# Two mixture-of-experts blocks around an attention block on one core: the expert choice is written by another engine, and a loop of TensorE changes place

## The chip, the core and the metric

The kernel runs on one core of a Trainium2 chip. Its time is the device time of one execution in microseconds; a lower one is better. All shapes are fixed, all weights and inputs are f32 and start in the chip's main memory.

The engines are named as in the profile: PE is TensorE (PEld its weight loads), DVE is VectorE, ACT is ScalarE, POOL is GpSimd, SP is SyncE, which here only issues transfers. Each works off its own queue in order, and they wait for each other by counting semaphores.

## What is computed

The input has 2,048 tokens of 128 numbers. With `ln` the layer norm over a token's numbers:

```python
x = x + 0.5 * ffn(ln(x))
x = x + attn(ln(x))
x = x + 0.5 * ffn(ln(x))
```

`attn` is causal attention with 16 heads, 4 key-value heads and rotary positions on 8 sequences of 256 tokens. `ffn` is the same in both places, with the same weights; cut to what matters:

```python
scores = sigmoid(tokens @ router_w)                 # 64 experts in 8 groups
expert_mask = best 4 groups by their largest score
masked_scores = where(expert_mask, scores, 0.0)
topk_w, topk_idx = top_k(masked_scores, 8)
topk_w = topk_w / clip(topk_w.sum(-1), 1e-9) * 2.5
# each expert takes its first 64 tokens in token order; the rest are dropped
g, u = dispatch @ gate_w, dispatch @ up_w
expert_out = (silu(g) * u) @ down_w
output = sum over the chosen experts of expert_out * topk_w
output = output + (silu(tokens @ shared_gate_w) * (tokens @ shared_up_w)) @ shared_down_w
```

## The kernel before, in words

Tokens lie on the 128 partitions in 16 tiles. A feed-forward block `ffn(n)`, n = 0 or 1, is written once for each engine and runs in these stages.

**Router and choice.** TensorE computes the logits, ScalarE the sigmoid (line 778) in two halves of 8 tiles. VectorE's `choose(n)` works through each half: group maxima (line 975), the best groups (lines 977 to 983), scores outside them set to zero (line 984), the 8 largest scores of a token (line 993), and a copy `left` of the scores in which these 8 are replaced by -1 (line 996). Then `sel`, one where `left` is negative, is written in bf16 with the experts ahead of the tiles, so that neighbouring elements of a token lie 16 elements apart (line 998). Between the second half's masking and its largest scores VectorE also multiplies the shared expert's hidden values (line 990). After both halves come the sum of the chosen scores, its floor, inverse and factor (lines 1001 to 1004), and `wdense`, the weight of every token for every expert: scores masked by `left` < 0 (line 1007), then times the token's factor (line 1009). SyncE stores the normalised tokens and `wdense` as rows of a table in main memory (lines 303 and 305).

**Slots.** From `sel` TensorE forms running counts with a triangular matrix, eight products into two banks (line 484); ScalarE copies the two banks to `incl` (lines 784 and 785); TensorE adds up what lies before each row (line 490), and then the second pair of the shared expert's products (line 471). VectorE reads the result into `base` (line 1015) and derives one-hot slots from it, and TensorE, ScalarE and VectorE turn these, chunk by chunk, into the token number of each expert's slot (lines 501 to 505, 801, 1046, 1048).

**Experts.** There are 8 chunks of 8 experts. GpSimd gathers the table's rows by token number, four gathers a chunk (line 347, each chunk's first behind a wait on line 346). TensorE transposes them (line 521), multiplies by gate and up weights (line 534), transposes the hidden values (line 547) and multiplies by the down weights (line 558). VectorE weights the outputs and splits them with ScalarE into three bf16 parts `yw` (lines 1079 to 1116). `near_combine(c)` adds a chunk's outputs to the tokens of the first 6 tiles with one-hot matrices (line 571), two chunks behind the rest.

**Later tiles.** A slot's token can lie beyond the first 6 tiles only if an expert is rarely chosen. After the second last combining, TensorE reads the last tile in use into a register (line 598) and walks through a loop over the 5 pairs of later tiles with a condition ahead of each body (lines 599 and 600). VectorE has the same loop (line 1136), which ends with a small write at line 1151. SyncE stores tiles 6 to 15 of the result after that (line 334). In the profiled execution no product of line 604 took place.

**End of a block.** The last combining follows (line 608), ScalarE copies the two banks of sums (line 831), TensorE transposes them (line 612), VectorE adds them to `x` (line 1158). After the first block attention begins with statistics and normalisation on VectorE and transpositions on TensorE (line 429); after the second, SyncE stores tiles 0 to 5 (line 336).

In ScalarE's queue the order around the change is:

```python
for r in range(2):
    act.wait_ge(s_sgu, 2 * n + r + 1)
    nc.scalar.activation(hs[:, r, :], bank[r][:, :], ACT.Silu).then_inc(s_ssilu, 1)
act.wait_ge(s_inc, n + 1)
nc.scalar.copy(incl[:, 0:4, :], bank[4][:, :])
nc.scalar.copy(incl[:, 4:8, :], bank[5][:, :]).then_inc(s_incl, 1)
```

`step(...)` on VectorE lets the engine wait for the end of the instruction before it goes on.

Of the kernel before, what the change touches and what calls it, by code (L numbers as in the profile page):

```python
# [5 lines left out]
def macaron_block(nc, x_in, wq_in, wkv_in, wo_in, router_in, gu_in, down_in, sg_in, su_in, sd_in, const_in, out):  # L6
# [4 lines left out]
    ALU = mybir.AluOpType  # L11
    ACT = mybir.ActivationFunctionType
    AX = mybir.AxisListType.X

    P = 128
    B, T, C = x_in.shape
    TILES = B * T // P
# [5 lines left out]
    E, I, K, CAP = 64, 64, 8, 64  # L23
# [3 lines left out]
    CH = E * TILES // P  # L27
# [3 lines left out]
    FAST = 6  # L31
# [4 lines left out]
    with ctx:  # L36
# [3 lines left out]
        def sem(name):  # L40
            return ctx.enter_context(nc.semaphore(name))
# [10 lines left out]
        ident = piece(P)  # L52
# [46 lines left out]
        scores = sb("scores", [P, TILES, E])  # L99
# [5 lines left out]
        left = sb("left", [P, TILES, E])  # L105
# [77 lines left out]
        s_sc = sem("scores")  # L183
        s_sel = sem("selected")
# [237 lines left out]
        def _(pe):  # L422
# [9 lines left out]
            def ffn(n):  # L432
# [54 lines left out]
                last.then_inc(s_inc, 1)  # L487
# [108 lines left out]

                pe.wait_ge(s_far_i, n + 1)
# [9 lines left out]

                near_combine(CH - 1)
                for b in range(2):
                    pe.wait_ge(s_ncopy, 2 * n + b + 1)  # L610
                    for t in range(4 * b, min(4 * b + 4, FAST)):
                        last = nc.tensor.transpose(bank[2 * b][:, (t % 4) * P:(t % 4 + 1) * P],
                                                   near_sum[:, t * P:(t + 1) * P], ident)
                    last.then_inc(s_ntr, 1)
# [140 lines left out]
        def _(act):  # L755
# [13 lines left out]
            def ffn(n):  # L769
# [13 lines left out]
                act.wait_ge(s_inc, n + 1)  # L783
                nc.scalar.copy(incl[:, 0:4, :], bank[4][:, :])
                nc.scalar.copy(incl[:, 4:8, :], bank[5][:, :]).then_inc(s_incl, 1)
# [136 lines left out]
        def _(dve):  # L922
            vec = nc.vector
            steps = [0]

            def step(ins):

                steps[0] += 1
                ins.then_inc(s_dve, 1)
                dve.wait_ge(s_dve, steps[0])  # L930
# [36 lines left out]
            def choose(n):  # L967

                for r in range(2):
# [25 lines left out]
                    for i in tiles:  # L995
                        last = vec.match_replace(left[:, i, :], top[:, i, :], scores[:, i, :], -1.0)
                    step(last)
                    vec.tensor_scalar(sel[:, :, q].rearrange("p e i -> p i e"), left[:, q, :], 0.0, None, ALU.is_lt)\
                        .then_inc(s_sel, 1)
# [5 lines left out]
                if n == 1:  # L1005
                    dve.wait_ge(s_tab, 32)
                step(vec.scalar_tensor_tensor(out=wdense[:, :, :], in0=left[:, :, :], scalar=0.0,
                                              in1=scores[:, :, :], op0=ALU.is_lt, op1=ALU.mult))
                vec.tensor_tensor(wdense[:, :, :], wdense[:, :, :], wsum[:, :].unsqueeze(2).to_broadcast([P, TILES, E]),
# [379 lines left out]
```

## Time and profile before

| what | value |
|---|---|
| three timed runs | 537.82, 540.14 and 540.53 us, median 540.14 us |
| the profiled execution | 538.48 us |
| its span from the first to the last event in the profile | 536.7 us |
| busy in that span: TensorE | 447.2 us |
| VectorE | 338.1 us |
| ScalarE | 306.4 us |
| GpSimd | 199.8 us |
| mean clock granted to TensorE | 0.91 of full speed |

The first feed-forward block takes up about the first 121 us of the span, attention lies between, and the second block runs from about 429 us to the end. The profile shows one execution. Each instruction has a start and a duration; "[1.94 <-issue]" behind it means that its engine was idle for 1.94 us before it and that nothing the profile records released it. An engine's name in that place is the one it had waited for. Matmuls are pipelined, and their ends are modelled. Two instructions of one engine can overlap by some hundredths of a microsecond.

### The profile page before, as it was taken

The numbers are of one execution on the slowest core, as the hardware profiler recorded it, in microseconds if no ns is written. First come the engines' busy times: TensorE is split into PE (matmuls) and PEld (weight loads), VectorE is DVE, ScalarE is ACT, GpSimd is POOL, SyncE is SP. The second block draws the span as 40 slices with busy tenths as digits, with TensorE's granted clock in tenths as the row PEclk, the third lists the DMA queues.
The fourth block names the chain that finished last, engine by engine and source line by source line (L and its number), as shares of the span: only waits on it lengthen the run. The fifth ranks groups of instructions, "written<-read, shape, count | busy, mean of one in ns | idle before, by whom it ended". The sixth has DMA issues, their size and how long they took to land.

```text
span 536.7 us, 11191 instructions
## 1 busy us (share of the span) xinstructions
PE 447.2 (83%) x3234; PEld 312.3 (58%) x3248; DVE 338.1 (63%) x1430; ACT 306.4 (57%) x995; POOL 199.8 (37%) x250
## 2 busy tenths in 40 slices
PE   0945799985589999999999999999999665579995
PEld 0834667651356666666676766666666435467763
DVE  4798476635666565566565656656566389666662
ACT  1417443321278778787787877877888440833331
POOL 2004775003154373544644536346233000677200
PEclk9975699996589999999999999999999895579999
DMA  8933322000011011111111010110110021122102
GB/s 264 412 117 70 80 73 56 1 1 1 20 41 40 22 40 26 35 34 29 35 25 40 20 41 20 39 40 20 40 29 14 1 79 40 52 77 73 38 1 79
DMA packets 24066, 29.04 MB, mean 54 GB/s; under 512 B 7888, under 2 KB 18256, under 8 KB 23760
## 3 DMA queue, kind: packets, MB, share of 16 engines
q1 hardware_dynamic: 20800, 21.41, 14.0%
q0 software_dynamic: 3072, 6.30, 4.3%
q10 hardware_dynamic: 144, 0.76, 0.4%
q8 instruction: 20, 0.33, 0.2%
q14 instruction: 30, 0.25, 0.2%
HBM read 15.87 MB, written 4.19 MB: 37 GB/s over the span
## 4 chain that ended last, share of the span: by engine, by line
PE 65%; DVE 16%; issue 6%; ACT 5%; POOL 4%; DMA 2%; DVEq 1%; ACTq 0%; SPq 0%; POOLq 0%
PE bank L571 11%; PE bank L684 9%; PE bank L662 7%; PE bank L653 5%; PE bank L635 5%; PE bank L650 5%; PE bank L696 5%; POOL bufB L347 4%; PE bank L620 4%; PE bank L671 4%; DVE bufB L1228 3%; PE bank L558 3%; PE bank L534 2%; DVE xn L958 2%; PE bank L547 1%
## 5 line engine op out<-in xcount | busy, mean ns | idle before, releaser
L347 POOL DMA_INDIRECT bufB<-gather_table,token_u x64 | 65.6, 1026 | 97.1 <-DVE token_u L1048 78.5
L863 ACT COPY bufB<-bank 128x384 f32<-128x384 f32 x128 | 61.2, 478 | 46.5 <-PE bank L662 37.8
L1228 DVE TENSOR_TENSOR bufB<-bank,bufB 128x256 f32<-128x256 f32 x64 | 27.2, 425 | 92.3 <-PE bank L653 82.5
L381 POOL TENSOR_TENSOR inv_wide<-rinv,const 128x256 f32<-128x256 f32 x64 | 49.2, 769 | 80.8 <-DVE rinv L1219 80.8
L662 PE MATMUL bank<-const,bufC 128*128 128x128 f32 x384 | 68.7, 288 | 0.0
L571 PE MATMUL bank<-bufA,bufB 128*128 128x256 bf16 (+1 forms) x370 | 62.0, 324 | 4.8 <-issue 4.2
L372 POOL TENSOR_TENSOR bufA<-bufA,const 128x512 f32<-128x512 f32 x32 | 43.4, 1356 | 56.9 <-DMA bufA<-bufA 56.9
L856 ACT ACTIVATE bufC<-bufB,nmax 128x256 f32<-128x256 f32 x128 | 63.9, 499 | 0.0
L662 PEld LDWEIGHTS bank<-const,bufC 128*128 128x128 f32 x384 | 41.8, 141 | 34.8 <-issue 28.2
L854 ACT ACTIVATE bufC<-bufB,nmax 128x128 f32<-128x128 f32 x128 | 52.2, 408 | 11.8 <-DVE nmax L1238 11.2
L571 PEld LDWEIGHTS bank<-bufA,bufB 128*128 128x128 bf16 x384 | 37.4, 98 | 28.9 <-issue 4.3
L1238 DVE CUSTOM_DVE_ANT_0 bufB<-bank,const 128x256 f32<-128x256 f32 x128 | 53.6, 419 | 0.0
L653 PE MATMUL bank<-bufC,bufA 64*128 64x256 f32 x256 | 39.4, 385 | 0.0
L696 PE MATMUL bank<-wo,bufB 128*128 128x128 f32 x256 | 39.3, 276 | 0.0
L1235 DVE CUSTOM_DVE_ANT_0 bufB<-bank,const 128x128 f32<-128x128 f32 x128 | 35.3, 276 | 4.5 <-PE bank L653 4.3
L635 PE MATMUL bank<-xnT,wq 128*128 (+1 forms) x128 | 35.9, 406 | 1.3 <-DVE hT L1208 0.8
L696 PEld LDWEIGHTS bank<-wo,bufB 128*128 128x128 f32 x256 | 33.7, 192 | 0.3 <-issue 0.3
L671 PE MATMUL bank<-const,inv_wide 128*128 128x128 f32 x128 | 25.8, 283 | 9.6 <-DVE bufB L1228 9.6
L429 PE MATMUL bank<-const,xn 128*128 128x128 f32 x48 | 11.2, 382 | 26.9 <-DVE xn L958 26.9
L650 PE MATMUL bank<-bufC,bufA 64*128 64x128 f32 x256 | 32.1, 328 | 0.7 <-DVE nmax L1238 0.7
L1102 DVE TENSOR_TENSOR hidden<-hg,bank 64x256 f32<-64x256 f32 x32 | 13.4, 419 | 29.8 <-ACT hg L816 29.5
L684 PE MATMUL bank<-bufB,bufC 128*64 128x256 f32 (+1 forms) x256 | 28.6, 345 | 0.0
(139 smaller groups left out, 911.1 us busy)
## 6 DMA issues: line engine op xcount, KB each, us to landing
bufA<-bufA SPq DMA_DIRECT2D x128, 64.0 KB, 2.0
w_gu<-gate_up_dram SPq DMA_DIRECT2D x1, 4096.0 KB, 12.7
w_down<-down_dram SPq DMA_DIRECT2D x1, 2048.0 KB, 17.1
gather_table<-xn SPq DMA_DIRECT2D x2, 1024.0 KB, 10.9
x<-x_dram SPq DMA_DIRECT2D x4, 256.0 KB, 6.5
gather_table<-wdense SPq DMA_DIRECT2D x2, 512.0 KB, 3.8
bufB<-gather_table,token_u POOLq DMA_INDIRECT x64, 2.7
const<-shape_constants_dram ACTq DMA_DIRECT2D x1, 741.5 KB, 5.2
```

The source lines that it names most:

```text
L347: nc.gpsimd.indirect_dma_start(out=rows[:, j, :], out_offset=None, in_=table, in_offset=bass.IndirectOffsetOnAxis(ap=token_u[:, j:j + 1], ...
L571: last = mm(bank[NEAR_BANK[b]][:, 0:cols.stop - cols.start], yw[:, 4 * c + q, part, :], near_onehot[:, c % 2, q, cols], start=(c == 0 and ...
L635: last = mm(bank[2][:, k * T:(k + 1) * T], wq[:, 4 * g + 2 * k:4 * g + 2 * k + 2, :].rearrange("p h d -> p (h d)"), xs, start=True, stop=True)
L650: mm(banks[k][:, 0:P], qT[halves[k], p, 0:P], kT[halves[k], slot, p // 4, 0:P], start=True, stop=True)
L653: last = mm(banks[k][:, P:3 * P], qT[halves[k], p, P:T], kT[halves[k], slot, p // 4, :], start=True, stop=True)
L662: last = nc.tensor.transpose(bank[4 + h % 2][:, t * P:(t + 1) * P], pr[:, h % 4, t * P:(t + 1) * P], ident)
L684: last = mm(o[:, 0:T] if kt == 0 else o[:, P:T], kvn[slot][:, kt, G * D + g * D:G * D + (g + 1) * D], pt[:, 0:T] if kt == 0 else pt[:, T:3 ...
L696: last = mm(bank[7][:, j * C:(j + 1) * C], yT[:, q, j * P:(j + 1) * P], wo[:, q, :], start=(q == 0 and j == 0), stop=(q == PAIR - 1 and j ...
L854: nc.scalar.activation(pr[:, r, 0:P], sm[:, k, 0:P], ACT.Exp, bias=nmax[:, k, 0:1], scale=-1.0, accum_out=sums[:, 0:1])
L856: nc.scalar.activation(pr[:, r, P:3 * P], sm[:, k, P:3 * P], ACT.Exp, bias=nmax[:, k, 1:2], scale=-1.0, accum_out=sums[:, 1:2]).then_inc(s ...
L863: nc.scalar.copy(pT[:, h % 4, :], bank[4 + h % 2][:, 0:3 * P]).then_inc(s_pt, 1)
L1238: vec.tensor_tensor_reduce(out=sm[:, k, P:3 * P], in0=s[:, P:3 * P], in1=causal, scale=-0.125, scalar=3e38, op0=ALU.add, op1=ALU.min, accu ...
```

## The change

It has three parts. VectorE no longer writes `sel`: it signals after each half's last replacement, and ScalarE writes that half of `sel` as Relu(-`left`), which is 1 where `left` is -1 and 0 elsewhere; the counts' products signal after each bank, and ScalarE's first copy waits for the first bank alone. `wdense` is no longer masked: every score is multiplied by the token's factor (only entries of chosen experts are read later). TensorE's loop over later tiles stands behind the last combining and the transpositions.

```diff
@@ TensorE, counts
                     last = mm(bank[4 + c // 4][:, (c % 4) * P:(c % 4 + 1) * P],
                               sel[:, c * EC:(c + 1) * EC, :].rearrange("p e i -> p (e i)"), tri[:, :],
                               start=True, stop=True)
-                last.then_inc(s_inc, 1)
+                    if c % 4 == 3:
+                        last.then_inc(s_inc, 1)
@@ TensorE, end of the block
                 down(CH - 1)
                 near_combine(CH - 2)
 
+                near_combine(CH - 1)
+                for b in range(2):
+                    pe.wait_ge(s_ncopy, 2 * n + b + 1)
+                    for t in range(4 * b, min(4 * b + 4, FAST)):
+                        last = nc.tensor.transpose(bank[2 * b][:, (t % 4) * P:(t % 4 + 1) * P],
+                                                   near_sum[:, t * P:(t + 1) * P], ident)
+                    last.then_inc(s_ntr, 1)
+
                 pe.wait_ge(s_far_i, n + 1)
                 last_tile = pe.value_load(far_i[0:1, 0:1], min_val=0, max_val=TILES * P)
                 with pe.Fori(FAST // 2, TILES // 2) as it:
...
-                near_combine(CH - 1)
-                for b in range(2):
-                    pe.wait_ge(s_ncopy, 2 * n + b + 1)
...
@@ ScalarE
-                act.wait_ge(s_inc, n + 1)
+                for r in range(2):
+                    act.wait_ge(s_marked, 2 * n + r + 1)
+                    q = slice(TILES // 2 * r, TILES // 2 * (r + 1))
+                    nc.scalar.activation(sel[:, :, q].rearrange("p e i -> p i e"), left[:, q, :], ACT.Relu,
+                                         scale=-1.0).then_inc(s_sel, 1)
+                act.wait_ge(s_inc, 2 * n + 1)
                 nc.scalar.copy(incl[:, 0:4, :], bank[4][:, :])
+                act.wait_ge(s_inc, 2 * n + 2)
                 nc.scalar.copy(incl[:, 4:8, :], bank[5][:, :]).then_inc(s_incl, 1)
@@ VectorE
                     for i in tiles:
                         last = vec.match_replace(left[:, i, :], top[:, i, :], scores[:, i, :], -1.0)
-                    step(last)
-                    vec.tensor_scalar(sel[:, :, q].rearrange("p e i -> p i e"), left[:, q, :], 0.0, None, ALU.is_lt)\
-                        .then_inc(s_sel, 1)
+                    last.then_inc(s_marked, 1)
...
-                step(vec.scalar_tensor_tensor(out=wdense[:, :, :], in0=left[:, :, :], scalar=0.0,
-                                              in1=scores[:, :, :], op0=ALU.is_lt, op1=ALU.mult))
-                vec.tensor_tensor(wdense[:, :, :], wdense[:, :, :], wsum[:, :].unsqueeze(2).to_broadcast([P, TILES, E]),
+                vec.tensor_tensor(wdense[:, :, :], scores[:, :, :], wsum[:, :].unsqueeze(2).to_broadcast([P, TILES, E]),
                                   ALU.mult).then_inc(s_wdn, 1)
```

## Rows read from the trace of the kernel before

**Rows 1.** Chain that ended last, second block's choice: start us, us, what.

```profile
448.22 1.24 DVE sel L998
...
450.22 1.24 DVE wdense L1007
451.48 1.22 DVE wdense L1009
```

**Rows 2.** Timeline, second block's choice: start us, us, engine, line, operation, idle before.

```profile
433.03 0.69 DVE L975 TENSOR_REDUCE gmax<-scores 128x64 f32<-128x512 f32 x1 [0.58 <-ACT scores L778]
...
439.38 0.21 DVE L996 MATCH_REPLACE8 left<-top,scores 128x64 f32<-128x64 f32 x1
...
441.16 0.65 DVE L977 MAX8 gtop<-gmax 128x8 f32<-128x8 f32 x8
...
447.97 0.21 DVE L996 MATCH_REPLACE8 left<-top,scores 128x64 f32<-128x64 f32 x1
...
449.09 0.37 DVE L1001 TENSOR_REDUCE wsum<-top 128x16 f32<-128x128 f32 x1
...
449.52 1.03 PE L484 MATMUL bank<-tri,sel 128*128 128x128 bf16 x8 [1.49 <-DVE sel L998]
...
450.59 0.58 ACT L784 CAST incl<-bank 128x512 bf16<-128x512 f32 x1 [11.41 <-PE bank L484]
...
451.71 0.19 PE L490 MATMUL bank<-incl,before 128*128 128x8 bf16 x1 [1.17 <-ACT incl L785]
...
451.84 3.09 PE L471 MATMUL bank<-w_sd,hs 64*128 64x128 f32 x16
452.63 0.16 DVE L1015 COPY base<-bank 128x8 f32<-128x8 f32 x1
...
455.50 0.27 PE L501 MATMUL bank<-ext,slot_tile 128*128 128x3 bf16 x4 [0.57 <-DVE slot_tile L1023]
```

**Rows 3.** Timeline, first block's second half of the choice, VectorE.

```profile
35.64 0.21 DVE L996 MATCH_REPLACE8 left<-top,scores 128x64 f32<-128x64 f32 x1
...
40.28 0.16 DVE L1015 COPY base<-bank 128x8 f32<-128x8 f32 x1
```

**Rows 4.** Groups by line, ScalarE: count, busy us, mean ns, idle before.

```profile
L824 ACT CAST bufB<-bufC 128x512 bf16<-128x512 f32 x16 | 9.9, 619 | 9.3 <-DVE bufC L1079 9.3
```

**Rows 5.** Line 998 alone: ns min/median/max, first and last start.

```profile
L998 DVE TENSOR_SCALAR sel<-left x4: 1237/1242/1348, 27.2 to 448.2; 128x512 bf16<-128x512 f32 x4
```

**Rows 6.** Chain that ended last, where it leaves the gathers, both blocks.

```profile
66.37 2.98 DMA bufB<-gather_table,token_u
...
468.55 2.67 DMA bufB<-gather_table,token_u
```

**Rows 7.** Timeline, last combining of both blocks, and VectorE's loop in the second.

```profile
116.18 3.85 PE L571 MATMUL bank<-bufA,bufB 128*128 128x512 bf16 x23 [2.25 <-issue]
...
528.12 3.85 PE L571 MATMUL bank<-bufA,bufB 128*128 128x512 bf16 x23 [1.94 <-issue]
528.87 0.06 DVE L1150 MEMSET far<- 1x1 f32 x1 [3.11 <-issue]
```

**Rows 8.** Timeline, attention's first transpositions on TensorE.

```profile
124.79 0.63 PE L429 MATMUL bank<-const,xn 128*128 128x128 f32 x4 [3.87 <-DVE xn L958]
```

**Rows 9.** Windows at the end: busy by engine, granted clock, DMA share, GB/s last.

```profile
532.00:532.50 0.50, 0.47 (x5) 0.24 (x4) 0.06 (x1) 0.37 (x1) 0.00 (x0) 1.00 0.52 160
...
534.00:534.50 0.50, 0.00 (x0) 0.00 (x0) 0.00 (x0) 0.00 (x0) 0.00 (x0) 1.00 0.12 38
```

**Rows 10.** Timeline, issue of the last store.

```profile
533.48 0.38 SPq L336 DMA_DIRECT2D result<-x  x1
```

**Rows 11.** Window at attention's entry, columns as in rows 9.

```profile
130.00:134.00 4.00, 3.22 (x6) 1.18 (x4) 2.37 (x13) 0.20 (x1) 3.58 (x8) 0.50 0.02 4
```

**Rows 12.** Chain that ended last, second block: line 534 early and later.

```profile
473.23 1.91 PE bank L534 x16
...
486.64 1.02 PE bank L534 x16
```

More of the change, by code:

```diff
@@ L183, in macaron_block @@
         s_sc = sem("scores")
+        s_marked = sem("chosen_marked")
         s_sel = sem("selected")
@@ L606, in ffn @@
                             last.then_inc(s_fcmb[n], 1)
-                near_combine(CH - 1)
-                for b in range(2):
-                    pe.wait_ge(s_ncopy, 2 * n + b + 1)
[L611 to L614, printed above, removed]
             def kv_proj(b, j, use_at):
```

## The prediction

> **What bounds the kernel now.** I read the chain of waits first, because a removed instruction is worth something only where it stands on that chain. In both feed-forward blocks the chain enters the expert choice on VectorE and stays there: it goes through the write of `sel`, the masked write of `wdense` and the scaled write of `wdense` [rows 1], and `base` is the next in that queue [rows 2]. The reader is to see that VectorE's own queue sets the time there: `base` (line 1015) stands behind the weight table in the same queue, although the prefix that it needs is finished earlier.
>
> Then I read the timeline of the same stretch for the distances [rows 2, 3]. Call L the end of the last replacement (line 996) of a half. In the second block the first half has L = 439.38 + 0.21 = 439.59, and the next half's second step (line 977) starts at 441.16, which is L + 1.57. The second half has L = 447.97 + 0.21 = 448.18, and `base` starts at 452.63, L + 4.45. In the first block that last distance is 40.28 - 35.85 = 4.43. TensorE's part is shorter: its `before` product starts at 451.71 and takes 0.19, so it is done at 451.90, 0.7 us before `base` [rows 2].
>
> Next, who waits for what comes after `base`: in both blocks the chain goes on through slots and GpSimd's gathers. In the second block it leaves GpSimd for a gather's landing at 468.55, in the first at 66.37, and from there it is TensorE's [rows 6]. So a `base` that comes earlier moves all of the block with it. The table store moves earlier by more than the gathers do (below), so it can't become last by this change.
>
> Last, the end of each block. TensorE stands idle in front of its last combining for 2.25 us in the first block and 1.94 us in the second, with no other engine named as the cause [rows 7]. No product of line 604 stands in the trace: the loop over later tiles is walked through and every body skipped. That walk is the idle time.
>
> **The change, part by part.**
>
> *First half's `sel` leaves VectorE.* The next half's reduction no longer stands behind the strided write. Alone it takes 0.69 us [rows 2]; it starts about 0.08 before the replacement's end (the overlap that the scaled `wdense` and `base` show: 451.48 + 1.22 against 452.63), and 0.04 passes before the next step. That step comes at L - 0.08 + 0.69 + 0.04 = L + 0.65 in place of L + 1.57, a gain of 0.92 a block, taken alike for both: **1.85 us**. ScalarE's Relu for this half has the whole second half as cover, some 8 us. A longer one would matter only if the second Relu came to stand behind it.
>
> *Second half: two paths now meet at `base`.* VectorE: the sum (line 1001, 0.37) starts at L - 0.08; between the end of `sel` (449.46) and the masked write (450.22) lie 0.76 us of small steps, which stay; then the scaled write alone, 1.22. VectorE is ready for `base` at L - 0.08 + 0.37 + 0.76 + 1.22 - 0.07 = L + 2.2 [rows 1, 2]. (The table is then stored from L + 2.27 on in place of L + 4.52.) TensorE and ScalarE: Relu starts at L + 0.02 and takes R. The prefix products follow 0.06 later, as they did behind `sel` (449.46 to 449.52). From their start to the `before` product it was 2.19 us: 1.07 to the first copy, then 1.12 for two copies. The first copy may now start after four of the eight products, so the second follows at 1.07, takes 0.6 and hands over at about 1.72. With 0.19 for the product and 0.05 to VectorE, `base` comes at L + 0.02 + R + 0.06 + 1.96 = L + 2.04 + R. As long as R is over 0.16 us this path is the later one, so the saved masked write (1.26 us from 450.22 to 451.48) is worth nothing beyond that point: it is cover for the prefix.
>
> R isn't in the trace. The nearest ScalarE row, 128x512 from f32 to bf16 written contiguously, takes 0.62. The nearest row by write pattern is the `sel` write on VectorE itself: 512 elements, two bytes each, 32 bytes apart, in 1.24 (up to 1.35); the masked write does 1024 contiguous elements in 1.24 [rows 1, 4, 5]. So on VectorE that pattern ran at half pace. I take R = 1.1, ScalarE's row lengthened in nearly that ratio, with 0.62 and 1.35 as ends. Then `base` is at L + 3.15: gains of 1.30 and 1.28, together **2.6 us** (3.55 at 0.62, 2.1 at 1.35).
>
> The Trainium skill speaks against this move: *ScalarE: Activation LUTs*, "Rules for kernel authors", says of relu "Use VectorE, not ScalarE", and its figures there (0.3 us and 0.83 ns an element) would give an estimate of 0.72 us for such an instruction; the sum would then be 9.1. *SBUF — State Buffer* ("SBUF cachelines") says that each access to a new 16-byte line pays a penalty, which the `sel` row bears out on VectorE; no run here shows it on ScalarE.
>
> *A small loss behind it.* After the `before` product TensorE does the shared expert's second pair, 3.09 us from 451.84, and was free 0.57 before the slot products at 455.50 [rows 2]. Now `base` follows `before` by 0.24 in place of 0.92, so the slot products are due 0.24 + 2.87 = 3.11 after `before`, and the pair ends 0.13 + 3.09 = 3.22 after it: 0.1 late a block, **-0.2 us**.
>
> *A table load for Relu* is costed at nothing: it would fall in the first half's Relu, under the same cover of 8 us.
>
> *The loop goes behind the combining.* The last combining needs `yw` of the last chunk, which VectorE finished 3.11 us before its 528.87 row, at 525.76; the combining before it ended 1.94 before 528.12, at 526.18 [rows 7]. So nothing else holds it, and both idle times vanish, less a hand-over of 0.05: **4.1 us**. The walk issues no product and no DMA. In the first block it now stands before attention's first transpositions, where TensorE waits 3.87 us for the normalised tokens anyway [rows 8]; the walk took 2.25 of visible time, and VectorE's own walk of the same loop, its waits included, 3.11 [rows 7]. Both fit. Were that cover gone it would cost up to 2.25. In the second block nothing follows on TensorE, and it is over before the last store lands.
>
> *What is late next at the end* is the store. The first store hangs on VectorE's walk (its end is the 528.87 row), not on TensorE's, so the two issues come 1.94 closer. The second is issued at 533.48 and moves data from about 534.44; the first moved its data until about 532.27 [rows 9, 10]. With the second 1.94 earlier its data starts at 532.50, still behind the first: the gain is kept, by 0.2.
>
> Sum: 1.85 + 2.6 - 0.2 + 4.1 = 8.35 us. The profiled execution took 538.48, which gives 530.1. The runs shown have 537.82 to 540.53 and a median 1.66 above the profiled one; from the mean of all four, 539.24, the sum gives 530.9. I forecast 531.0.
>
> **Rivals.**
>
> *The walk isn't hidden.* If it delays attention's start and the end of the program by what it cost before, 4.1 us stay lost: 539.24 - 4.25 = 535.0. Against it speak the 3.87 us of waiting [rows 8] and the empty queue at the end. Chance 0.09.
>
> *The gain in the choice gets lost before the gathers land* (some wait between `base` and the gathers that the trace doesn't show as near): only the loop's 4.1 stays, 535.1. For it: GpSimd issues the gathers at its own pace. Against: by line 346 the first one waits for VectorE's token numbers, and these hang on `base`. Chance 0.06.
>
> *Relu is slow on ScalarE.* From R = 2.4 on, `base` is no earlier than before, and 1.85 - 0.2 + 4.1 = 5.75 are left: 533.5. The change breaks even at R = 2.4 + 5.75/2 = 5.3. The skill's rule on relu, named above, points this way. Every row of that size on either engine stays under 1.4 [rows 4, 5]. Chance 0.05.
>
> *The other side: TensorE's clock.* At attention's entry it is granted half its speed, 0.50 in 130 to 134 [rows 11], that is 1.2 GHz of its 2.4, after TensorE has stood idle for 3.87 us [rows 8]; the same products (line 534) take 1.91 and, later in the block, 1.02 [rows 12], which is what the two levels make of them. Both orders leave that idle time, but its place relative to the work before it changes. Where TensorE sets the pace, each microsecond longer at half clock loses about 0.5, so the change turns slower when the low stretch at an entry lasts 17 us longer than before; at 22 us longer it would be 541.9. The opposite, a clock that doesn't fall, would give a few microseconds back. Nothing in the rows makes either likely: chance 0.04 for slower.
>
> **How the numbers follow.** The forecast's own case, all steps hidden as I put them and R between 0.62 and 1.35, has 0.76; it spans 539.24 - 9.3 = 529.9 to 539.24 - 7.8 = 531.4, and with the 1.4 us by which runs of one kernel differ, 528.5 to 533. The range reaches to the two cases at 535 and a little below the forecast's own for a clock that stays up: 527.5 to 535.5. A measurement tells about 0.5% (2.7 us) from no change, so faster means under 537.4. All cases but the clock's lie there; I leave something for several misses at once: faster 0.91, within 0.5% 0.05, slower 0.04.
>
> **What the profile after would show.** The wait of the prefix products ends on ScalarE's Relu, and R can be read off; `base` waits for TensorE, 3 to 3.3 us after L; no idle time in front of the last combining in either block; attention's first transpositions still wait for the normalised tokens; the two stores of the result are issued about 2.5 us apart. I am wrong if R is over 2, if TensorE's first wait in attention ends on nothing named, or if the granted clock is low in a stretch where it was high.

## The result and the profile after

| | before | after |
|---|---|---|
| median of 7 runs each, us | 539.71 (537.78 to 540.53) | 534.68 (533.44 to 536.9) |
| ratio after to before | | 0.9921, interval 0.9894 to 0.9948 |
| profiled execution, its span, us | 538.48, 536.7 | 534.21, 532.3 |

The change makes the kernel faster by 0.8%, about 4.3 us, where 8.35 were forecast: roughly half. 534.7 lies inside the wide range but above the forecast's own one (528.5 to 533). Which half is missing is read off by the steps of the sum.

**The choice.** The first fence is the timeline of the changed kernel, second block, around the end of the choice (start, duration, engine, line, operation, idle time before and its releaser). It answers to [rows 2].

```profile
436.91 0.21 DVE L1004 MATCH_REPLACE8 left<-top,scores 128x64 f32<-128x64 f32 x1
...
437.04 0.67 DVE L983 TENSOR_REDUCE gmax<-scores 128x64 f32<-128x512 f32 x1
437.75 0.64 DVE L985 MAX8 gtop<-gmax 128x8 f32<-128x8 f32 x8
...
444.56 0.21 DVE L1004 MATCH_REPLACE8 left<-top,scores 128x64 f32<-128x64 f32 x1
...
444.80 2.37 ACT L788 ACTIVATE sel<-left 128x512 bf16<-128x512 f32 x1 [5.30 <-DVE left L1004]
...
447.23 1.03 PE L485 MATMUL bank<-tri,sel 128*128 128x128 bf16 x8 [2.61 <-ACT sel L788]
447.88 0.59 ACT L791 CAST incl<-bank 128x512 bf16<-128x512 f32 x1 [0.70 <-PE bank L485]
...
449.00 0.19 PE L492 MATMUL bank<-incl,before 128*128 128x8 bf16 x1 [0.74 <-ACT incl L793]
...
449.24 0.17 DVE L1019 COPY base<-bank 128x8 f32<-128x8 f32 x1 [2.30 <-PE bank L492]
...
452.15 0.27 PE L503 MATMUL bank<-ext,slot_tile 128*128 128x3 bf16 x4
```

The first half works as forecast: its L is 436.91 + 0.21 = 437.12, the next half's second step starts at 437.75, L + 0.63 (forecast L + 0.65, before L + 1.57). From the first half's L to the second's, 444.77, it is 7.65 us in place of 8.59, a gain of 0.94.

The second half doesn't. VectorE now waits 2.30 us for TensorE's prefix, TensorE 2.61 us for ScalarE's Relu, and the Relu takes 2.37 us. `base` comes at 449.24 - 444.77 = L + 4.47; before it was L + 4.45 [rows 2]. Nothing is gained. In the first block, the same view (for [rows 3]):

```profile
34.58 0.21 DVE L1004 MATCH_REPLACE8 left<-top,scores 128x64 f32<-128x64 f32 x1
...
34.82 2.37 ACT L788 ACTIVATE sel<-left 128x512 bf16<-128x512 f32 x1 [5.31 <-DVE left L1004]
...
39.27 0.17 DVE L1019 COPY base<-bank 128x8 f32<-128x8 f32 x1 [2.33 <-PE bank L492]
```

L is 34.79, `base` L + 4.48, before L + 4.43 [rows 3].

**The loop.** TensorE's timeline at the end of the first block, with VectorE's row of the normalised tokens `xn`, and, in the last two rows, of the second. These rows answer to [rows 7, 8]; line 573 is the combining, line 603 the final transpositions, line 430 attention's first ones.

```profile
108.72 7.96 PE L573 MATMUL bank<-bufA,bufB 128*128 128x512 bf16 x48
116.52 1.06 PE L603 MATMUL bank<-const,bufC 128*128 128x128 f32 x6
...
120.19 1.11 DVE L966 TENSOR_SCALAR xn<-x,meanvar,rstd 128x128 f32<-128x128 f32 x4
121.88 1.09 PE L430 MATMUL bank<-const,xn 128*128 128x128 f32 x4 [4.30 <-DVE xn L966]
...
518.39 7.96 PE L573 MATMUL bank<-bufA,bufB 128*128 128x512 bf16 x48
...
526.19 1.06 PE L603 MATMUL bank<-const,bufC 128*128 128x128 f32 x6
```

The last two combinings run as one group of 48 products: both idle times of [rows 7], 2.25 and 1.94, are gone. But the wait in front of attention has grown from 3.87 [rows 8] to 4.30. `xn` is finished at 120.19 + 1.11 = 121.30; TensorE starts 0.58 later, before it was 0.15. VectorE is the releaser named, yet TensorE was not ready when it was released.

The transpositions themselves also took longer, 1.09 in place of 0.63. Windows around them, before and then after (busy by engine, then the granted clock: 1.00, the 2.4 GHz level, and 0.50, the 1.2 GHz one, TensorE having stood idle for 3.87 and 4.30 us):

```profile
124.70:125.50 0.80, 0.63 (x4) 0.42 (x4) 0.00 (x0) 0.05 (x1) 0.00 (x0) 1.00 0.00 0
121.80:123.00 1.20, 1.09 (x4) 0.71 (x4) 0.00 (x0) 0.00 (x1) 0.00 (x0) 0.50 0.00 0
```

**The end.** Timeline of the stores and SyncE's waits, against [rows 10]:

```profile
525.35 0.38 SPq L335 DMA_DIRECT2D result<-x  x1
...
527.88 0.38 SPq L337 DMA_DIRECT2D result<-x  x1
```

```profile
SPq L36 <- DMA result<-x: 2.8, 1, 2.8
...
SPq L36 <- PEq L36: 1.0, 1, 1.0
```

The stores stand 2.53 apart, as forecast, and the last is issued 5.60 us earlier than at 533.48 [rows 10]. The span ends only 4.4 earlier: 4.4 us lie behind that issue in place of 3.2. At the end SyncE waits 2.8 us for the landing and then another 1.0 for TensorE's sequencer (PEq), whose last work in the program is the loop.

So, of the profiled pair: 1.9 from the first halves, nothing from the second ones, 4.2 from the idle times, some 0.5 from small shifts between slots and combining; given back are 0.9 at attention's entry (0.43 of it the later start, 0.46 the transpositions at the lower clock) and 1.2 at the end. That makes 4.5, against spans 4.4 apart.

### The profile page after: what moved, and what is told of

It is laid out like the page before. It is cut to its first block, busy times and chain, and to the rows that moved or that the text cites. A ratio compares the mean times of both kernels' runs of the same rounds, so it can differ in the third digit from the quotient of the medians.

```text
span 532.3 us, 11203 instructions
## 1 busy us (share of the span) xinstructions
PE 444.7 (84%) x3248; PEld 309.9 (58%) x3248; DVE 332.2 (62%) x1424; ACT 316.1 (59%) x999; POOL 199.0 (37%) x250
## 4 chain that ended last, share of the span: by engine, by line
PE 67%; DVE 12%; ACT 6%; issue 6%; POOL 5%; DMA 3%; DVEq 0%; ACTq 0%; SPq 0%; POOLq 0%
PE bank L573 12%; PE bank L686 9%; PE bank L664 8%; PE bank L655 5%; PE bank L637 5%; PE bank L652 5%; PE bank L698 5%; POOL bufB L348 5%; PE bank L622 4%; PE bank L673 4%; DVE bufB L1232 3%; PE bank L560 2%; PE bank L536 2%; PE bank L472 2%; DVE xn L966 2%
## 5 line engine op out<-in xcount | busy, mean ns | idle before, releaser
L573 PE MATMUL bank<-bufA,bufB 128*128 128x512 bf16 (+1 forms) x384 | 64.7, 326 | 0.0
```

The source lines that it names most:

```text
L573: last = mm(bank[NEAR_BANK[b]][:, 0:cols.stop - cols.start], yw[:, 4 * c + q, part, :], near_onehot[:, c % 2, q, cols], start=(c == 0 and ...
```

## Experiments

Two theories stood at the start. *Relu theory:* ScalarE's write of lone two-byte elements is what cost the second half its gain; the formula L + 2.04 + R holds. Its rival: ScalarE is slow at this Relu in any layout. *Walk theory:* the loop's walk is longer than the idle time it showed, and sticks out where it was put. Its rival: it is hidden, and clock or transfers take the rest.

**Shapes of the write, alone.** Seven Relus and four compares behind the last work of the program: bf16 32 bytes apart, contiguous, f32 64 bytes apart, runs of 8, and bf16 4, 8 and 16 bytes apart on ScalarE; 32 bytes apart, contiguous, runs of 8 and 4 bytes apart on VectorE.

```diff
+ nc.scalar.activation(sel[:, :, 0:8].rearrange("p e i -> p i e"), src, ACT.Relu, scale=-1.0)
...
+ for gap, at in ((2, 512), (4, 1536), (8, 3584)):
+     nc.scalar.activation(many[:, at:at + 512 * gap].rearrange("p (x g) -> p x g", g=gap)[:, :, 0],
+                          src.rearrange("p i e -> p (i e)"), ACT.Relu, scale=-1.0)
...
```

> The changed kernel, with seven Relu instructions added at the end of ScalarE's queue and four comparisons at the end of VectorE's, all of 128x512 f32 to scratch tiles, so that the cost of the write pattern is measured by itself; nothing of the computation is left out, and only the tail of the span grows. Theory one (ScalarE pays for each write that lands in another 16-byte stretch): the write with neighbours 32 bytes apart takes 2.37 us again, contiguous bf16 0.62, f32 64 bytes apart as much as bf16 32 bytes apart, 4 and 8 bytes apart something between, and the form that reads left in the other order and writes runs of eight bf16 (16 bytes) is near 0.62. Theory two (any two-byte write that isn't contiguous is slow): 4 bytes apart already takes 2.37, f32 64 bytes apart about 0.62. On VectorE: 1.24 for 32 bytes apart, and 0.69 or less contiguous; how much less says why the ratio that I used for ScalarE was wrong.

One run, 538.14 us with the added work. Groups by line of that kernel, every shape apart (busy us, mean ns of one); first ScalarE, then VectorE:

```profile
L845 ACT ACTIVATE sel<-left 128x512 bf16<-128x512 f32 x1 | 2.4, 2432 | 0.0
...
L847 ACT ACTIVATE hs<-left 128x512 f32<-128x512 f32 x1 | 1.1, 1109 | 0.0
L848 ACT ACTIVATE bufB<-left 128x512 bf16<-128x512 f32 x1 | 1.1, 1077 | 0.0
L846 ACT ACTIVATE bufB<-left 128x512 bf16<-128x512 f32 x1 | 1.0, 958 | 0.0
```

```profile
L1182 DVE TENSOR_SCALAR bufA<-left 128x512 bf16<-128x512 f32 x1 | 1.3, 1296 | 0.0
L1184 DVE TENSOR_SCALAR bufA<-left 128x512 bf16<-128x512 f32 x1 | 0.7, 677 | 0.0
L1185 DVE TENSOR_SCALAR bufA<-left 128x512 bf16<-128x512 f32 x1 | 0.6, 635 | 0.0
L1187 DVE TENSOR_SCALAR bufA<-left 128x512 bf16<-128x512 f32 x1 | 0.5, 501 | 0.0
```

Line 851 alone, the three gaps (ns min/median/max):

```profile
L851 ACT ACTIVATE bufB<-left x3: 809/1361/2565, 531.8 to 533.5; 128x512 bf16<-128x512 f32 x3
```

The kernel's write, bf16 32 bytes apart (line 845), takes 2.43 us; the same numbers written contiguously (846) 0.96. Read in the other order, so that eight two-byte elements are written side by side (848), it is 1.08, though the read is now strided. The three on line 851 take, in the order in which they start, 0.81 at 4 bytes, 1.36 at 8 and 2.57 at 16. So the pattern of the write sets the time, and most of the 2.4 us isn't Relu as such; contiguous it still takes half as long again as the cast's 0.62 [rows 4]. Each theory of the expectation fails in one place: f32 elements 64 bytes apart (847) take 1.11, where the first expected as much as for the kernel's write, and two-byte elements 4 bytes apart take 0.81, where the second expected 2.37. Why the f32 write is cheap stays open. VectorE pays for the kernel's pattern 1.30 against 0.68.

**The write in runs of 8, by ScalarE.** The changed kernel, with the Relu reading in the other order.

```diff
- nc.scalar.activation(sel[:, :, q].rearrange("p e i -> p i e"), left[:, q, :], ACT.Relu,
+ nc.scalar.activation(sel[:, :, q], left[:, q, :].rearrange("p i e -> p e i"), ACT.Relu,
```

> One line of the changed kernel: ScalarE's Relu reads left with the experts ahead of the tiles and so writes sel in runs of eight neighbours (16 bytes). If the cost lies in the write (my theory), Relu takes 0.6 to 1.0 us in place of 2.37, base comes 2.7 to 3.1 us after the last replacement in place of 4.47, and the kernel is 2.8 to 3.5 us faster than the changed one: 531.2 to 531.9 us at the median of 534.68. If a strided read costs as much as a strided write, Relu stays at 2.3 and the time at 534.7.

532.59 us (530.5 to 534.97, 4 runs), ratio 0.9897 (0.9846 to 0.9948). Timeline, first block:

```profile
34.37 0.21 DVE L1004 MATCH_REPLACE8 left<-top,scores 128x64 f32<-128x64 f32 x1
...
34.61 1.06 ACT L788 ACTIVATE sel<-left 128x512 bf16<-128x512 f32 x1 [3.55 <-DVE left L1004]
...
37.74 0.17 DVE L1019 COPY base<-bank 128x8 f32<-128x8 f32 x1 [1.01 <-PE bank L492]
```

With R = 1.06 `base` is at L + 3.16, which is the forecast's place (L + 3.15 for R = 1.1), and both are a little above what was expected here. The formula was right, within 0.06, and only R was wrong. The trace settles that; the interval of the times alone overlaps the changed kernel's.

**Second half by VectorE.** The first half stays with ScalarE, the second is written by VectorE as before.

```diff
...
+ if r == 0:
      last.then_inc(s_marked, 1)
+ else:
+     step(last)
+     vec.tensor_scalar(sel[:, :, q].rearrange("p e i -> p i e"), left[:, q, :], 0.0, None, ALU.is_lt)\
+         .then_inc(s_sel, 1)
```

> The changed kernel with the second half of sel written by VectorE as before; the first half stays with ScalarE. If the slow Relu of the second half is what ate the gain in the choice, base comes 3.2 to 3.4 us after the last replacement in place of 4.47 in both blocks, and the kernel is 2.2 us faster than the changed one: 532.5. If something else holds base (the prefix or its copies), it stays at 4.4 and the time at 534.7.

531.4 us (530.8 to 531.89, 4 runs), ratio 0.9857 (0.9823 to 0.9892). Timeline, first block:

```profile
34.36 0.21 DVE L1002 MATCH_REPLACE8 left<-top,scores 128x64 f32<-128x64 f32 x1
34.60 1.24 DVE L1007 TENSOR_SCALAR sel<-left 128x512 bf16<-128x512 f32 x1
...
37.92 0.17 DVE L1022 COPY base<-bank 128x8 f32<-128x8 f32 x1
```

L is 34.57 and `base` starts at 37.92, L + 3.35, 1.13 a block earlier than with ScalarE.

**The two parts apart.** The loop's move alone, in the kernel before; and the choice and weight table alone, in the changed kernel with the loop put back.

```diff
  near_combine(CH - 2)
+ near_combine(CH - 1)
+ for b in range(2):
...
  pe.wait_ge(s_far_i, n + 1)
```

> The kernel before with the third part of the change alone: TensorE's loop behind the last combining and the transpositions. By the walk theory the two idle times of 2.25 and 1.94 us in front of the last combining go, and attention's entry gives back about 0.4 to 0.9 and the end 1.2, so it is 2.0 to 2.5 us faster than before: 536.4 to 536.9 at a median of 538.9. If the walk were hidden in its new place, as I had it, it would be 4.1 faster, 534.8.

535.62 us (534.77 to 536.14, 4 runs), ratio 0.9935 (0.9913 to 0.9957): 3.5 us less by the ratio, between the two theories, and its interval holds values of both. The trace decides: attention's first transpositions wait [4.30] and start 0.58 after `xn`, and SyncE's waits at the end are again 2.8 us for the landing and 1.0 for TensorE's sequencer, with the span ending 4.5 us after the last issue (529.54 to 534.0). Both losses belong to the loop.

> The changed kernel with the loop back in its old place, so the first two parts alone. By the slow Relu (2.37 us) each block gains 0.92 to 0.95 in the first half and nothing in the second, 1.9 us together and 0.2 to 0.5 in how chunks meet their gathers: about 2 us faster than before, 536.9 at a median of 538.9. If Relu had taken the 1.1 that I forecast it would be 4.2 faster, 534.7.

536.52 us (535.63 to 539.02, 9 runs), ratio 0.9959 (0.9941 to 0.9977): 2.2 us less, what the first halves alone give. The loop's idle times are back at 2.13 and 1.84, attention waits [3.87], and 3.1 us lie behind the last issue.

**No walk at all.** TensorE's loop is left out of the changed kernel, and with it the products for tiles 6 to 15, of which the profiled execution has none.

```diff
- pe.wait_ge(s_far_i, n + 1)
- last_tile = pe.value_load(far_i[0:1, 0:1], min_val=0, max_val=TILES * P)
- with pe.Fori(FAST // 2, TILES // 2) as it:
...
```

> The changed kernel without TensorE's loop over later tiles (left out: the products for tokens in tiles 6 to 15, of which this input has none). Theory: the walk through the loop is over 4 us long and half of it ran ahead of the engine's work before, so in its new place it delays attention's first transpositions (0.58 us after the normalised tokens, 0.15 before) and the end of the program (SyncE waits 1.0 us for TensorE). Without it both go: attention starts 0.43 earlier, the end 1.0, 1.4 us in all, 533.2; the clock may give up to 0.5 more. Rival: the delay at attention's entry is the lower clock or the first instructions after a long pause, and the end is the two stores meeting; then 0.58 and 1.0 stay and so does 534.7.

532.86 us (531.4 to 536.75, 6 runs), ratio 0.9913 (0.9876 to 0.995). TensorE at attention's entry, then SyncE's waits at the end:

```profile
121.12 0.96 PE L430 MATMUL bank<-const,xn 128*128 128x128 f32 x4 [3.86 <-DVE xn L955]
```

```profile
SPq L36 <- DMA result<-x: 2.4, 1, 2.4
SPq L36 <- PEq L36: 0.2, 1, 0.2
```

Both losses vanish: 3.86 in place of 4.30, and 3.2 us from the last issue (526.32) to the end of the span (529.5). The loop makes them. By the time alone this couldn't be said: 0.9913 and 0.9921 don't differ.

**One test ahead of the loops.** In the changed kernel TensorE and VectorE ask once whether a later tile is in use.

```diff
  last_tile = pe.value_load(far_i[0:1, 0:1], min_val=0, max_val=TILES * P)
- with pe.Fori(FAST // 2, TILES // 2) as it:
+ with pe.If(last_tile >= FAST * P):
+     with pe.Fori(FAST // 2, TILES // 2) as it:
...
```

> The changed kernel with one test ahead of each loop over later tiles, on TensorE and on VectorE, that skips the whole loop where no later tile is in use; nothing is left out. If five tests and a walk are what takes over 4 us, one test takes 1 to 2: TensorE's part is then hidden at attention's entry and at the end as in the kernel without the walk (transpositions 0.15 us behind the normalised tokens, 3.2 us from the last store's issue to the end), 1.4 us faster than the changed kernel, 533.2; VectorE's idle time before its small write falls from 3.1 to under 2, and the first store is issued earlier, which is worth nothing more. If entering the construct costs it and not its turns, both stay.

535.02 us (532.51 to 537.19, 5 runs), ratio 0.9921 (0.9892 to 0.995): no gain that can be measured. Yet the walks are short now: VectorE's idle times, 3.37 us in the first block and 3.11 in the second, become 0.84 and 0.60, and attention starts after [3.86]. The end did not get better, as it was expected to. The span still ends 4.4 us after the last issue, at 529.79, and now it is the landing that is late:

```profile
SPq L36 <- DMA result<-x: 3.6, 1, 3.6
SPq L36 <- PEq L36: 0.2, 1, 0.2
```

The transfers of that stretch (529.5 to 534.2) show what else moved (packets, MB, share of 16 engines):

```profile
q1 hardware_dynamic: 784, 0.39, 27.4%
q8 instruction: 1, 0.02, 1.9%
```

One packet on the instruction queue, 0.02 MB of code, starts at 530.5, just ahead of the store's data, which begins at about 530.7. Its 1.9% of 16 engines over 4.7 us are 1.4 us of a single one. In the windows of 532.5 to 533.5 the DMA share is 0.07 and 0.06, a sixteenth: one engine is late. In the kernel without the walk no code packet lies at the end. In the kernel before it starts at 529.0 to 529.5, ahead of the first store's data, and there it is the first store (640 KB) that is late, 4.6 us from issue to landing:

```profile
result<-x SPq DMA_DIRECT2D x1, 640.0 KB, 4.6
...
result<-x SPq DMA_DIRECT2D x1, 384.0 KB, 2.8
```

With the choice alone, the loop in the same place, the first store takes 4.7; in every other kernel here it takes 3.7. In the changed kernel the second one takes 3.2, in this one 4.0. But in the changed kernel the packet starts only at about 530.6, when the last of the store's data is on its way and one engine is already some 0.3 us behind. That the packet caused the 0.4 there isn't shown.

**The best choice, and the table's mask.** `sel` by ScalarE in the first half and VectorE in the second, both in runs of 8; the edit is shown against the kernel with the second half by VectorE. This was run with both tests (first), with the loops as changed (second), and with a test for TensorE alone (third).

```diff
- nc.scalar.activation(sel[:, :, 0:TILES // 2].rearrange("p e i -> p i e"), left[:, 0:TILES // 2, :], ACT.Relu,
+ nc.scalar.activation(sel[:, :, 0:TILES // 2], left[:, 0:TILES // 2, :].rearrange("p i e -> p e i"), ACT.Relu,
- vec.tensor_scalar(sel[:, :, q].rearrange("p e i -> p i e"), left[:, q, :], 0.0, None, ALU.is_lt)
+ vec.tensor_scalar(sel[:, :, q], left[:, q, :].rearrange("p i e -> p e i"), 0.0, None, ALU.is_lt)
```

> The version that the runs so far point to: the changed kernel with the first half of sel written by ScalarE and the second by VectorE, both reading left in the other order and writing runs of eight neighbours, and one test ahead of each loop over later tiles. VectorE's write took 0.64 in that form, so base should come 2.6 to 2.75 us after the last replacement (4.47 in the changed kernel, 3.34 with the strided write on VectorE). Against the changed kernel 2 x 1.75 for that and 1.4 for the walk, 4.9 us: 529.8. If reading in the other order is slower behind the replacement than it was by itself, base comes at 3.3 and the time is 531.0.

> The same with both loops as in the changed kernel. Against the changed kernel only the way sel is written differs: base at 2.7 in place of 4.47 us after the last replacement in both blocks, 3.5 us faster, 531.0 to 531.5. Against x_best_pe it lacks what TensorE's walk costs, 0.4 us at attention's entry and 1.0 to 1.2 at the end; if that is what the walk costs, it is slower than x_best_pe by 1.4 us.

> The version with sel written in runs of eight neighbours and the one test ahead of the loop on TensorE alone; VectorE's loop as before. With the test on both engines the last store took 4.6 us from its issue to the end of the span in place of 3.2, with one transfer engine still moving data over a microsecond after the others. If that comes from VectorE's shorter walk (the first store then goes out 3 us earlier), it goes away here: 3.2 us from issue to end, and 1.0 to 1.4 us faster than with both tests, near 530 us. If it comes from TensorE's skip, it stays, and so does the time, 531.0 to 531.4.

The three take 531.01 (530.2 to 534.18, 6 runs; ratio 0.9865, 0.984 to 0.9889), 532.15 (529.86 to 536.88, 4 runs; 0.9895, 0.9821 to 0.997) and 530.06 us (528.8 to 533.54, 4 runs; 0.9843, 0.9785 to 0.9901). Timeline of the second, first block:

```profile
34.30 0.21 DVE L1002 MATCH_REPLACE8 left<-top,scores 128x64 f32<-128x64 f32 x1
...
34.55 0.59 DVE L1007 TENSOR_SCALAR sel<-left 128x512 bf16<-128x512 f32 x1
...
37.22 0.17 DVE L1022 COPY base<-bank 128x8 f32<-128x8 f32 x1
```

VectorE's write takes 0.59 and `base` is at L + 2.71, as expected. As with the test before, the two kernels that have one still show 4.6 and 4.8 us behind the last issue, and a landing that SyncE awaits 3.9 and 4.1 us. The first two came out later than the 529.8 and 531.0 to 531.5 expected. The third came near 530, the time that went with a short end, but its end is long: the tail stays with TensorE's test, as the other theory had it, and the time agrees by luck. The intervals of the three overlap, so their times rank none of them.

The mask went back into the weight table, once in the changed kernel and once in the second of these:

```diff
+ step(vec.scalar_tensor_tensor(out=wdense[:, :, :], in0=left[:, :, :], scalar=0.0,
+                               in1=scores[:, :, :], op0=ALU.is_lt, op1=ALU.mult))
- vec.tensor_tensor(wdense[:, :, :], scores[:, :, :], wsum...
+ vec.tensor_tensor(wdense[:, :, :], wdense[:, :, :], wsum...
```

> The changed kernel with the mask of wdense back on VectorE (1.23 us more between the sum's factor and the scaled write). With Relu at 2.37 us base waits for TensorE until 4.47 us after the last replacement, and VectorE would be ready at 2.2 + 1.26 = 3.46: if that is so, base stays at 4.47 in both blocks and the mask's removal is worth nothing in the changed kernel. Rival: what VectorE does less reaches base after all, and base comes at 5.5 or later.

> The version with sel written in runs of eight neighbours (first half ScalarE, second half VectorE), its loops as in the changed kernel, and the mask of wdense back. There VectorE and TensorE reach base at nearly the same time (2.6 and 2.7 us after the last replacement), so the mask should show nearly in full: base at 3.8 to 3.9. Rival: it is hidden here too, and base stays at 2.7.

One run each, 534.18 and 534.73 us. In the changed kernel the masked table is done at 38.10 and `base` waits another 1.09 us for TensorE, to L + 4.51 (L = 34.68):

```profile
34.47 0.21 DVE L1004 MATCH_REPLACE8 left<-top,scores 128x64 f32<-128x64 f32 x1
...
36.87 1.23 DVE L1015 TENSOR_TENSOR wdense<-wdense,wsum 128x1024 f32<-128x1024 f32 x1
...
39.19 0.17 DVE L1021 COPY base<-bank 128x8 f32<-128x8 f32 x1 [1.09 <-PE bank L492]
```

In the other, `base` waits for nothing but VectorE's queue and comes at L + 3.96 (34.59 to 38.55) in place of 2.71. The same mask costs nothing behind a slow Relu and 1.25 us a block behind a fast write.

**Where the code is loaded.** The best choice with TensorE's test again, now ahead of the last combining, and VectorE's loop as it was.

```diff
+ pe.wait_ge(s_far_i, n + 1)
+ last_tile = pe.value_load(far_i[0:1, 0:1], min_val=0, max_val=TILES * P)
+ with pe.If(last_tile >= FAST * P):
...
  near_combine(CH - 1)
...
- pe.wait_ge(s_far_i, n + 1)
...
```

> The best choice (first half of sel by ScalarE, second by VectorE, both written in runs of 8), with TensorE's loop back in front of the last combining and behind one test; VectorE's loop as in both kernels. The code-load theory says: the 16 KB packet on the instruction queue that falls on the last store in the kernels that end with the loop or its test (it stands at 530.3 to 530.6 in the changed kernel) comes with the jump past the loop and now falls before that store, as in the kernel before; the span ends 3.2 us after the last store's issue in place of 4.4 to 4.8, and SyncE waits about 2.4 us for the landing and 0.2 for TensorE. TensorE's test, whose sequencer runs ahead of the queued products, shows under 0.6 us of idle time in front of the last combining, and attention's first transpositions follow the normalised tokens by 0.15. The time is about 1 us below that of the version with the test at the end: 529 (528 to 531.5). The rival, that the test itself lengthens the end wherever it stands: the tail stays at 4.4 or more and the time at 530 to 531.

531.86 us (528.35 to 532.97, 6 runs), ratio 0.9846 (0.9817 to 0.9876). The last two combinings are one group of 47 recorded products without idle time, attention starts after [3.87]. At the end, stores and waits:

```profile
525.37 0.38 SPq L335 DMA_DIRECT2D result<-x  x1
527.90 0.38 SPq L337 DMA_DIRECT2D result<-x  x1
```

```profile
SPq L36 <- DMA result<-x: 2.4, 1, 2.4
SPq L36 <- PEq L36: 0.2, 1, 0.2
```

The code packet now starts between 523 and 524, ahead of both stores, and the span ends 3.2 us after the last issue. Only the test's place differs from the third kernel above: the packet moved with the test, and the tail went with it. The rival, that the test lengthens the end wherever it stands, is out. That the packet and not something else about a test at the end makes the tail rests on the one late engine and on the late first stores above. The time did not come to the 529 expected, though the ratio is as low as the third kernel's, and its interval lies below the changed kernel's: it beats both kernels. What it lacks goes with the clock: five of the six runs had a mean granted clock of 0.897 to 0.904, and the one at 0.916 took 528.35.

## Why the prediction was wrong

That 534.7 lies inside the wide range is luck. The range reached there for two rivals, at 535.0 and 535.1, and neither came about as it was put; the time comes from two misses at once, the second halves and what the loop costs in its new place.

**Second half (2.6 us forecast, nothing measured): the step that failed.** The formula for `base` held: 4.47 against 2.04 + 2.37 = 4.41, and 3.16 against 3.10 at R = 1.06. What failed was R: 1.1 taken, 0.62 to 1.35 as ends, 2.37 measured. I lengthened ScalarE's contiguous row by the ratio that VectorE's write showed. Neither engine's price carries over: a contiguous Relu from `left` takes 0.96, not the cast's 0.62 [rows 4], and the scattered write costs ScalarE a factor of 2.5, VectorE one of 1.9. The case that came about is the rival "Relu is slow", whose condition, R from 2.4 on, the measured 2.37 all but meets, and which was given 0.05. The ScalarE row that I set against it was a contiguous one, and the scattered one was another engine's; neither could exclude it, and my upper end should have lain well above VectorE's 1.35.

The prediction named two pages of the Trainium skill here. *ScalarE: Activation LUTs*, "Rules for kernel authors", wants relu on VectorE, and for the second half the runs agree: 1.24 against 2.37 us for the same write, `base` 1.13 us earlier. Its figures gave an estimate of 0.72 us; the measured 0.96 contiguous and 2.37 scattered decide. *SBUF — State Buffer*, "Specifications (TRN2)", has each cross to a new 16-byte line pay a penalty. ScalarE's two-byte writes 4, 8 and 16 bytes apart agree in their order (0.81, 1.36 and 2.57 us); the f32 write at 64 bytes (1.11) does not.

**First half (1.85 us): right.** 0.94 in the second block, 1.0 in the first; the choice alone, with what little else it gives, is worth 2.2 us. The Relu there also took 2.35 and hid, as its cover of some 8 us said. Relu needed no table load of its own: none stands between the last Silu and it.

**The mask (nothing beyond the prefix): right,** and shown from both sides.

**The loss at the slot products (-0.2): nearly nothing.** Slots came 2.91 after `base` in place of 2.87.

**The loop (4.1 us): right in its first half, wrong in "both fit".** The idle times went. But I took the visible 2.25 for the walk's length. The walk behind an empty queue keeps TensorE from its next work for 4.30 us, as the entry of attention shows, where no code packet starts between 109 and 130 us; the cover there was 3.87. The rest, I read, was formerly done while queued products still ran; the test ahead of the last combining, which shows no idle time at all, fits that, but no run measures it by itself. Attention's entry loses 0.43. It was the rival "the walk isn't hidden", which I had as all or nothing.

**The last store ("the gain is kept, by 0.2"): wrong, by 1.2.** I looked for the data of the two stores on each other's way, and that did fit. The step that failed is "it is over before the last store lands": TensorE's sequencer holds up the end by 1.0 us after the landing, and the landing itself is 0.4 later. "The walk issues no product and no DMA" missed that a load of code goes with the loop; whether the sequencer was at the end still in the loop or waiting for that code, no run tells apart. The Trainium skill, *Runtime: NRT & Kernel Launch*, "Instruction fetch mechanics", says that a taken branch whose target isn't at hand forces a fetch of a 16 KiB block by DMA before execution can go on. The traces agree: one packet of 0.02 MB on the instruction queue, moving with the test and gone without the loop. Whose code it is they don't name.

**The clock: 0.46 us of the pair, and not by the loop's place.** In the kernel before it stood at 1.00 during attention's first transpositions, 0.63 us [rows 8], and at 0.50 from 126 on; after the change it stood at 0.50 already there, and line 430 took 1.09. So of the prediction's three signs of being wrong two came: R over 2, and a low clock in a stretch where it was high. But line 430 also took 1.09 with the loop in its old place (the choice alone) and 0.63 with it in the new one and the best choice, so the change doesn't decide it. The remaining sign, a wait that ends on nothing named, did not come: VectorE is named although TensorE was late.

## What to carry to other kernels

Before an elementwise write moves to another engine, find its price there with the same write pattern; if the trace has none, the upper end isn't that of the engine it leaves, and turning the loop order so that the read is strided and the write is not may settle it. Take an idle time in front of a branch as a lower bound for the branch's cost, as here 2.25 us showed of 4.30: in a new place more cover is needed than the idle time shows. At the end of this program the wait for the last store covered all but 1.0 us. The code that a branch loads can also meet a store there. An instruction that runs beside a longer path is free only as long as that path is long; the mask was free, then worth 1.25 us a block.

## What the runs showed of the hardware beside that

- The write pattern, 512 elements a partition: ScalarE 0.96 us contiguous, 1.08 in runs of 8 two-byte elements with a strided read, 2.43 for lone ones 32 bytes apart; VectorE 0.68, 0.64 and 1.30, and 0.50 for lone ones 4 bytes apart, less than contiguous.
- In the three kernels in which a code packet of 0.02 MB fell on the last store's data, the span ended 1.2 to 1.6 us later after the issue than in the one without TensorE's loop, and one of the 16 transfer engines finished late.
- Runs of one kernel scatter with TensorE's mean granted clock: the kernel with ScalarE's runs of 8 took 530.5 and 530.69 at 0.914, 534.97 and 534.49 at 0.899 and 0.901. What moves the clock from run to run stays open. It is why most of the conclusions here rest on traces and not on times.
